# Recommendation tower: transposes of two pairs in a row, Gram portions two and four pairs past their step

**Profiler page.** How to read it: one execution, slowest core, us unless ns; L and a number is a source line. 1 busy time by engine, 2 the same in 40 slices (tenths; PEclk the granted TensorE clock), 3 DMA queues, 4 the chain that set the end, 5 groups by cost and what they waited for, 6 DMA issues and landing times.

```text
span 593.4 us, 29555 instructions
## 1 busy us (share of the span) xinstructions
PE 534.9 (90%) x13240; PEld 488.4 (82%) x13240; DVE 305.2 (51%) x1031; ACT 265.8 (45%) x633; POOL 427.6 (72%) x451
## 2 busy tenths in 40 slices
PE   2777889999899999999899999998999999997977
PEld 1766778889798988989798998988888997996876
DVE  2988526555464536545284554644455563633350
ACT  2765425354453624445161544543354552532651
POOL 6777777777777777777777777777777777777700
PEclk9989899999999999999999999999999999998999
DMA  6776343443444344443433434343444434347300
GB/s 176 241 258 192 109 124 109 113 117 108 122 113 122 109 113 116 112 123 109 123 107 112 120 112 122 108 123 106 114 121 113 120 107 121 109 115 248 107 26 1
DMA packets 31170, 72.96 MB, mean 123 GB/s; under 512 B 10674, under 2 KB 15300, under 8 KB 30788
## 3 DMA queue, kind: packets, MB, share of 16 engines
q0 software_dynamic: 21312, 58.22, 34.3%
q1 hardware_dynamic: 9444, 12.61, 7.2%
q10 hardware_dynamic: 288, 0.23, 0.1%
HBM read 70.16 MB, written 0.01 MB: 118 GB/s over the span
## 4 chain that ended last, share of the span: by engine, by line
PE 81%; POOL 9%; issue 7%; ACT 1%; DMA 1%; DVE 0%; ACTq 0%; POOLq 0%
PE pick_ps L390 28%; PE gram_ps L373 19%; PE tr_ps L352 16%; PE mlp_ps L405 10%; POOL emb L338 9%; PE mlp_ps L424 5%; PE mlp_ps L416 3%; PE mlp_ps L431 2%; ACT wide L272 1%; DMA emb<-tables,rows 1%; ACT h L571 0%; DMA base<-table_base 0%; ACT h L577 0%; ACT xt L247 0%; DVE y L502 0%
## 5 line engine op out<-in xcount | busy, mean ns | idle before, releaser
L338 POOL DMA_INDIRECT emb<-tables,rows x444 | 426.8, 961 | 136.8 <-issue 129.9
L390 PE MATMUL pick_ps<-hot,parts 128*128 128x128 bf16 x3264 | 199.3, 221 | 2.3 <-issue 2.1
L247 DVE COPY xt<-tr_ps 128x512 f32<-128x512 f32 (+1 forms) x128 | 80.8, 646 | 232.5 <-PE tr_ps L352 210.8
L390 PEld LDWEIGHTS pick_ps<-hot,parts 128*128 128x128 bf16 x3264 | 189.5, 99 | 6.9 <-issue 3.8
L352 PE MATMUL tr_ps<-ident,emb 128*128 128x128 f32 x888 | 137.9, 282 | 35.3 <-issue 18.6
L373 PE MATMUL gram_ps<-xt 128*32 128x32 f32 x8192 | 129.1, 200 | 14.8 <-issue 10.7
L373 PEld LDWEIGHTS gram_ps<-xt 128*32 128x32 f32 x8192 | 102.0, 110 | 47.8 <-issue 42.3
L352 PEld LDWEIGHTS tr_ps<-ident,emb 128*128 128x128 f32 x888 | 99.9, 144 | 41.0 <-issue 37.1
L247 ACT COPY xt<-tr_ps 128x512 f32<-128x512 f32 (+1 forms) x128 | 75.6, 608 | 115.4 <-PE tr_ps L352 107.5
L558 ACT COPY xt<-pick_ps 128x256 f32<-128x256 f32 x68 | 42.1, 619 | 158.1 <-PE pick_ps L390 138.3
L484 DVE TENSOR_SCALAR hot<-want,row_of 128x128 bf16<-128x128 uint16 x544 | 96.8, 278 | 12.7 <-PE pick_ps L390 12.5
(11 more groups left out here) (21 smaller groups left out, 110.7 us busy)
## 6 DMA issues: line engine op xcount, KB each, us to landing
emb<-tables,rows POOLq DMA_INDIRECT x444
stage<-picked SPq DMA_DIRECT2D x10, 512.0 KB
want<-picked_ids SPq DMA_DIRECT2D x15, 160.0 KB, 3.5
parts<-w_last SPq DMA_DIRECT2D x1, 2048.0 KB, 9.8
w_sb<-w SPq DMA_DIRECT2D x1, 1024.0 KB, 8.0
w_sb<-w SPq DMA_DIRECT2D x1, 512.0 KB, 8.2
out<-y SPq DMA_DIRECT2D x16, 0.5 KB
dots<-low SPq DMA_DIRECT2D x14, 7.5 KB
```

The costliest lines, as they stand in the source:

```text
L247: return copy(here.rearrange("p h s (a f) -> p a h s f", f=nf), src)
L338: nc.gpsimd.indirect_dma_start(out=emb[:, g % RING, :], out_offset=None, in_=tables, in_offset=bass.IndirectOffsetOnAxis(ap=rows[:, g:g + ...
L390: last = nc.tensor.matmul(pick_ps[:, h, :], parts[:, i, f, v, h * P:(h + 1) * P], hot[:, n % 2, v, :], start=(v == 0 and i == 0), stop=(v ...
```

**Timings so far.**

| | before |
|---|---|
| time, median of 3 runs | 592.83 us (591.62 to 594.22) |
| the profiled execution's own time / its span | 595.18 us / 593.4 us |
| granted TensorE clock, mean over the span | 0.988 |
| TensorE matmul busy (PE) | 534.9 us (90%) |
| TensorE weight load busy (PEld) | 488.4 us (82%) |
| GpSimd busy (POOL) | 427.6 us (72%) |
| VectorE busy (DVE) | 305.2 us (51%) |
| ScalarE busy (ACT) | 265.8 us (45%) |
| picks, L390 | 3264 matmuls, 199.3 us |
| transposes, L352 | 888 matmuls, 137.9 us |
| Gram products, L373 | 8192 matmuls in 128 portions, 129.1 us |
| first layer, L405 | 448 matmuls, 60.6 us |

**Computes.**

```python
e = jnp.stack([tbl_0[ids[:, 0]], ..., tbl_31[ids[:, 31]]], axis=1)   # 2048 x 32 x 256
dots = jnp.einsum('bnd,bmd->bnm', e, e)
z = dots[:, iu, ju]                                                  # i < j, 496 of them
h = jnp.concatenate([z, dense_ctx], axis=1)                          # 2048 x 512
h = jnp.maximum(h @ W_top1 + b_top1, 0.0)                            # 512
h = jnp.maximum(h @ W_top2 + b_top2, 0.0)                            # 256
y = h @ W_top3
```

**Change tried.** Transposes, and the copies of their results, are issued for two pairs in a row (a turn), and then the other work of both pairs; from the first pair of the last tile on, pairs stand alone as before. The two Gram portions of a step, so far three and four pairs past the last pair of the step, are two and four pairs past it (the last tile keeps its own lag). Picks move to other pairs of a tile, the first-layer blocks to pairs 0 (two) and 2 (two), and the second layer one pair earlier.

```diff
--- before.py
+++ after.py
@@ -42,17 +42,17 @@
 RING = 20
 TR_SLOTS = 4
 
-LAG = 3
 SHARES = [range(0, 4), range(4, 8)]
+LAGS = [2, 4]
 UNITS = [(0, 1), (2, 3)]
 LAST_UNITS = [(0, 1), (2,), (3,)]
 LAST_LAG = 2
 HOT_LEAD = 3
 SPLIT_AT = [0, 3, 6, 9, 12]
 FIRST_PICK_AT = [3, 6, 9, 12, 15]
-PICK_AT = {4: [4, 6, 9, 11], 5: [4, 6, 8, 10, 12]}
-LAYER1_AT = {0: [0], 1: [1], 2: [2, 3]}
-LAYER2_AT = 5
+PICK_AT = {4: [6, 8, 9, 11], 5: [6, 8, 9, 11, 12]}
+LAYER1_AT = {0: [0, 1], 2: [2, 3]}
+LAYER2_AT = 4
 LAYER3_AT = 7
 PLAIN_LAYER1_AT = [9, 10, 11, 12]
 
@@ -108,6 +108,16 @@
         return max(first_gather(t) + n for n, (s0, _, ns, _) in enumerate(SPANS[t])
                    if s0 < (s + 1) * SS and s0 + ns > s * SS) // PAIR
 
+    def turns():
+
+        together = (first_pair(LAST) + 1) // 2
+        return [(2 * m, 2 * m + 1) for m in range(together)] + [(q,) for q in range(2 * together, NQ)]
+
+    def place_of(q):
+
+        t = max(t for t in range(NT) if first_pair(t) <= q)
+        return t, q - first_pair(t)
+
     def plain(t):
 
         return t >= NT - 2
@@ -124,11 +134,10 @@
     def shares_due(q):
 
         due = []
-        for t in {tile_of(gathers_of(min(p, NQ - 1))[0]) for p in (q - LAG - 2, q) if p >= 0}:
+        for t in sorted({tile_of(gathers_of(min(p, NQ - 1))[0]) for p in (q - LAGS[-1], q) if p >= 0}):
             for s in range(STEPS):
-                at = last_pair(t, s) + (LAG if t < LAST else LAST_LAG)
-                for k, groups in enumerate(SHARES):
-                    if min(at + (k if t < LAST else 0), NQ) == q:
+                for lag, groups in zip(LAGS, SHARES):
+                    if min(last_pair(t, s) + (lag if t < LAST else LAST_LAG), NQ) == q:
                         due.append((t, s, groups))
         return due
 
@@ -433,9 +442,11 @@
                 last.then_inc(layer3_done, 1)
 
             pe.wait_ge(ident_ready, 1)
-            for t in range(NT):
-                for i, q in enumerate(pairs_of(t)):
+            for turn in turns():
+                for q in turn:
                     transpose_pair(q)
+                for q in turn:
+                    t, i = place_of(q)
                     for due in shares_due(q):
                         multiply(*due)
                     for u, f in picks_due(t, i):
```

**Forecast.** GpSimd's gathers were taken to fix the last issue at 564.28 us, with the tail after the last pick setting the end; TensorE's savings mostly become waits, so the sum is about -0.5 us: 592.3 us, range 588.5 to 596.5 us.

**After the run.** New time over old: 1.0078, so slower.

The changed kernel takes 597.08 us, the median of 20 runs (593.17 to 603.37); the kernel before takes 591.57 us in 20 runs (589.54 to 594.22). The ratio is 1.0078, with a 95% interval of 1.0059 to 1.0097: slower by about 0.8%, or 4.6 us; the medians of all runs are 5.5 us apart, because the ratio leaves out two slow executions of the changed kernel (602.64 and 603.37 us).

A forecast was written before the change was run, and what follows sets the result against it.

The forecast's parts named there:

- waits for gathers: TensorE through the middle: nearly all of the 19 us and up to 32 us saved should become waiting for gathers.
- the gathers keep their pace: GpSimd's 444 gathers stay at 1.25 us, the last issue starting at 564.28 us whatever TensorE does.
- both savings: On TensorE: 104 turns save 0.18 us each, 19 us; spacing 128 Gram portions saves up to 32 us.
- the end: Tail from the last pick at 536.15 us: pick ends 1 us later or 1 to 2 us earlier; sum about -0.5 us.
- the stall: TensorE stands still 4.15 us until 545.22 us, after the last pick releases the last weights' load; about 48 us remain.
- The other side: Picks sharing a PSUM tile: a further microsecond's wait per tile puts TensorE behind GpSimd, about 602 us; slower given 0.18.

**Why the prediction was wrong.**

**The outcome.** The changed kernel takes 597.08 us against 591.57 us, ratio 1.0078; the forecast was 592.3 us, with 588.5 to 596.5 us as the range. By the ratio the loss is 4.6 us, in two parts of about the same size. The one is the second layer placed one pair earlier, at pair 4, in a kernel that works in turns of two pairs: with only this put back to pair 5, the changed kernel takes 593.89 us (ratio to the kernel before on the same chip 1.0037, so 2.4 us less), and with only this added to turns whose work otherwise stands where it did, the time goes from 593.82 us to 598.03 us (ratios 1.0039 and 1.0092, so 3.1 us more). The 95% intervals of each of these two comparisons just overlap, and the two edits agree. The other part is the turns themselves: alone they take 593.82 us, some 2.3 us over the kernel before. The new places without turns take 592.48 us, which is not told apart from the kernel before. The step of the prediction that failed is the one that let nearly all saved time go into waits for gathers, at no cost, and put the new place of the second layer at nothing.

**Right in part: the gathers keep their pace, and TensorE's saving became idle time.** The prediction said that GpSimd issues gathers at a fixed pace and that TensorE follows a few microseconds behind, so that TensorE's savings turn into waiting for gathers. GpSimd's last issue was at 562.79 us after the change and at 561.09 and 564.28 us in two executions before, and TensorE was busy 5.7 us less between 100 and 540 us with no pair gained. But it was not the gathers that held TensorE up. In that stretch of a second trace of the kernel before (an execution of 591.01 us; the first had 595.18 us) it was idle for 0.3 us ahead of transposes, and a pair's transposes began on average 7.8 us after the issue of its second gather (5.8 us in the first trace, 8.4 us after the change); the least for a pair in any trace is 2.8 us. So that no saving could reach the end is not shown.

**Wrong: what TensorE would wait for.** The prediction let the saved time go into waits for gathers, which cost nothing. In the changed kernel's trace TensorE did not wait for one gather between 100 and 540 us (0.0 us ahead of the transposes). It waited 7.3 us, in eight places, for ScalarE's first-layer activation ahead of the second layer. Pairs are numbered through the whole kernel, and the activation belongs to pair 3 of a tile, the second layer now to pair 4; the two fall into one turn only in tiles whose first pair has an odd number. These are tiles 2 to 5 and 10 to 13, and the eight waits stand in just these. The timeline of the changed kernel shows how:

```profile
478.77 0.50 PE L414 MATMUL mlp_ps<-dots,w_sb 128*128 128x128 f32 x3
...
479.11 1.04 PE L361 MATMUL tr_ps<-ident,emb 128*128 128x128 f32 x8
...
480.07 0.95 PE L382 MATMUL gram_ps<-xt 128*32 128x32 f32 x64
480.18 0.75 ACT L256 COPY xt<-tr_ps 128x256 f32<-128x256 f32 x2 [2.82 <-PE tr_ps L361]
...
480.78 1.15 ACT L584 ACTIVATE h<-mlp_ps,b_sb 128x128 f32<-128x128 f32 x4
...
481.98 2.05 PE L433 MATMUL mlp_ps<-h,w_sb 128*128 128x128 f32 x16 [0.96 <-ACT h L584]
```

The first layer (L414) was done at 479.27 us. ScalarE's order of work puts the copy of the turn's transposes ahead of the activation, so the activation (L584) ended only at 481.93 us; TensorE had one Gram portion to do in the meantime and stood still for 0.96 us. The change moves this layer "one pair earlier", and the forecast did not ask what ScalarE has in front of it. This wait is what the trace shows. That it is also how the loss comes about is not shown: with the second layer set early in the otherwise old order, the traced execution, the fastest of its eleven, had no such wait, while the median rose by 4.2 us. What the other executions do stays open.

**Wrong: the size of both savings.** Two pairs transposed in a row were put at 1.04 us against 2 x 0.61 us, 0.18 us a turn and 19 us in all. Those are durations of merged rows that overlap their neighbours. By starts, a single pair ahead of a Gram portion takes 537.69 - 537.15 = 0.54 us in the kernel before, and two take 537.28 - 536.31 = 0.97 us after: at most 0.11 us saved. Added up in this way from pair 30 (89.8 us in the second trace before, 93.0 us after) to the end of the last pick, and with the idle time kept apart:

| us, start to start | before | after |
|---|---|---|
| transposes | 90.5 | 86.1 |
| Gram portions | 106.0 | 101.0 |
| picks | 162.4 | 164.3 |
| layers | 78.0 | 78.9 |
| idle | 10.6 | 18.2 |
| the stretch | 447.6 | 448.1 |

The transposes gave 4.4 us and not 19, the Gram portions 5.0 us and not up to 32. These 9.4 us were spent again: 7.6 us more idle, and 2.8 us more in picks and layers. (The rows are added up from merged rows, so they hold to a few tenths. Idle time also differs between executions of one kernel: in the first trace before it is about 13 us in a stretch of 446.6 us.) The Trainium skill's page "Perfetto Trace Analysis", in its opening paragraph, calls matmul busy time a bad metric for judging how close a kernel is to its roofline, because matmuls are pipelined. Here it was as bad a measure of a saving: the merged transposes fell by 14.8 us of busy time between 100 and 540 us (106.1 to 91.3 us) where starts show 4.4 us.

**Wrong: the end.** The prediction let the last pick end 1 us later to 2 us earlier. It ended 3.73 us later than in the kernel's trace before at 591.01 us (541.04 against 537.31 us), and in these two traces the last transposes followed it by the same 29.7 and 29.8 us. That match is in part chance: with the second layer put back alone the last pick ended at 540.32 us, hardly earlier, and the last transposes began 28.4 us later, in an execution of 592.67 us. A TensorE lag of 2.6 us was there when tile 1's picks ended (89.6 against 87.0 us), because a pick had been set later while TensorE stood idle (its mean granted clock from 60 to 75 us was 0.54, against 0.80 before); but with those picks put back the lead was lost again by the last pick (540.44 us) and the time was no better (597.23 us in four runs). The last 1.63 us of the traced difference are the lower clock in the last block, which the kernel with the new places and no turns showed in its trace as well (9.02 us, at 592.48 us in the median); what part of it, if any, the change brings about is not shown.

**Wrong: the stall read as a fixture.** The wait of 4.15 us before the last tile's work was taken for a property of the kernel and made the tail look as if it could not get worse. In another execution of the same kernel it was 0.98 us.

**The other side.** The prediction's strongest way to a slower kernel was a further microsecond of waits in every tile, for a pick's copy and for later gathers, and 602 us. The size of the waits was about right (0.8 to 1.0 us in eight tiles), the thing waited for was another, and the cost was less than half (4.6 us against 602 - 591.6 = 10.4 us).

**Open.** Where the turns lose their 2.3 us. The trace of the turns alone, an execution of 593.84 us and so at the median, has the last pick at 538.86 us and the last transposes at 569.82 us, 1.5 us and 2.8 us later than the second trace before. With turns ended a tile earlier the kernel took 594.00 us, so that no gain is seen from the end; with turns begun at tile 2 it took 592.72 us, which leaves a loss at the start possible, with overlapping intervals.

**What to carry to other kernels.**

When work of one engine is grouped, look at every chain that leaves that engine and comes back: a producer and its consumer that had a step between them may now stand in one group, and the other engine's order decides the wait. Size a saving on a pipelined engine from one start to the next, never from the durations of merged rows. Before a stall in a trace carries a forecast, compare the traced execution's own time with the median: here it lay 3.6 us above, and the stall was mostly that execution's.

**What was not expected of the hardware.**

The same block of 64 matmuls took 7.38 us in one traced execution and 9.01 us in another, with a granted clock of 1.00 and of 0.83 (a mean of the two levels, 2.4 and 1.2 GHz). What came before was much the same: 1.81 us of matmuls in the 4 us ahead of it in the one, 1.76 us in the other. Three of eleven traces show the longer block, one of them of a kernel without turns; all three are of the five with new places. GpSimd's pace did not answer to TensorE's change: after the first 60 us or so its issues stand 1.25 us apart before it and after it.
